# Relative attention's constants: token products as rounded passes over split row halves

**Profiler page.** How to read it: one execution, slowest core, us unless ns; L and a number is a source line. 1 busy time by engine, 2 the same in 40 slices (tenths; PEclk the granted TensorE clock), 3 DMA queues, 4 the chain that set the end, 5 groups by cost and what they waited for, 6 DMA issues and landing times. The chain is left out here.

```text
span 2984.0 us, 44686 instructions
## 1 busy us (share of the span) xinstructions
PE 2553.8 (86%) x16776; PEld 1466.0 (49%) x16776; DVE 1854.2 (62%) x3645; ACT 1308.9 (44%) x2520; POOL 448.2 (15%) x1172
## 2 busy tenths in 40 slices
PE   5678898898988578875876999999999999999567
PEld 4345566666665334434444555555555555555343
DVE  3645555555553578865775666666666666666444
ACT  0213444444444146662332555555555555555434
POOL 0233333333333212221000000000000000000000
PEclk9999999999999579996995999999999999999779
DMA  0370331132300232200000000000000000000000
GB/s 30 124 155 6 51 51 24 28 51 51 51 1 1 47 45 33 33 1 26 1 1 9 1 1 1 1 1 1 1 1 1 1 1 1 1 1 1 1 18 13
DMA packets 25405, 64.64 MB, mean 22 GB/s; under 512 B 12905, under 2 KB 13868, under 8 KB 20044
## 3 DMA queue, kind: packets, MB, share of 16 engines
q1 hardware_dynamic: 25196, 61.79, 10.6%
HBM read 30.13 MB, written 9.44 MB: 13 GB/s over the span
## 5 line engine op out<-in xcount | busy, mean ns | idle before, releaser
L1132 DVE TENSOR_REDUCE wide_part<-psum 128x1 f32<-128x512 f32 x1024 | 656.9, 683 | 104.6 <-PE psum L1115 99.0
L432 ACT ACTIVATE wide_probs<-psum 128x512 f32<-128x512 f32 x1024 | 528.6, 604 | 399.1 <-PE psum L1127 373.5
L399 PE MATMUL psum<-wide_probs,X 128*64 128x512 f32 x2048 | 495.7, 605 | 0.0
L959 DVE TENSOR_REDUCE relative_part<-psum 128x1 f32<-128x512 f32 x360 | 233.0, 686 | 119.0 <-PE psum L931 61.0
L1115 PE MATMUL psum<-XH,wide_QH 64*128 64x512 f32 x1024 | 240.8, 463 | 28.8 <-DVE wide_part L1132 28.1
L399 PEld LDWEIGHTS psum<-wide_probs,X 128*64 128x64 f32 x2048 | 124.2, 136 | 230.0 <-issue 148.8
L530 POOL TENSOR_TENSOR H<-H,wide_scaled 128x256 f32<-128x256 f32 x64 | 47.0, 734 | 1181.5 <-DVE wide_scaled L471 1181.5
L1123 PE MATMUL psum<-wide_QH,XH 64*128 64x512 f32 x512 | 201.4, 393 | 0.0
L1122 PE MATMUL psum<-wide_QH,XH 64*128 64x512 f32 x512 | 201.4, 393 | 0.0
L1126 PE MATMUL psum<-wide_QH,XL 64*128 64x512 f32 x512 | 200.7, 392 | 0.0
L1127 PE MATMUL psum<-wide_QH,XL 64*128 64x512 f32 x512 | 200.5, 392 | 0.0
(11 more groups left out here) (308 smaller groups left out, 5157.3 us busy)
## 6 DMA issues: line engine op xcount, KB each, us to landing
rel_L<-turned SPq DMA_DIRECT2D x32, 512.0 KB, 12.1
turned<-rconst_staged SPq DMA_DIRECT2D x32, 256.0 KB, 2.4
rel_Q<-rel_R SPq DMA_DIRECT2D x48, 128.0 KB, 5.5
rel_K<-rel_R SPq DMA_DIRECT2D x48, 128.0 KB, 6.3
causal_Q<-turned SPq DMA_DIRECT2D x42, 128.0 KB, 5.3
causal_K<-turned SPq DMA_DIRECT2D x18, 128.0 KB, 6.3
ids<-tokens_dram SPq DMA_DIRECT2D x1, 2048.0 KB
rconst_turn<-rel_turn_dram SPq DMA_DIRECT2D x1, 2048.0 KB, 10.5
```

The source lines that it names most:

```text
L399: last = nc.tensor.matmul(m.bank(O_BANK)[g * W:(g + 1) * W, seen:], ops.values_of(i.g, i.y * GROUP + r), probs[(i.cycle * GROUP + r) % AHE ...
L432: nc.scalar.activation(probs[n % AHEAD][:, seen:], m.bank(S0 + n % SBANKS)[:, seen:], ACT.Exp).then_inc(exp_done, 1)
L959: return nc.vector.tensor_reduce(out, bank, axis=AX.X, op=ALU.max)
L1132: ops.maximum = lambda i, r, bank, out: nc.vector.tensor_reduce(out, bank, axis=AX.X, op=ALU.max)
```

**Starting point.**

| what | value |
|---|---|
| median of 3 executions | 2989.07 us (2987.51 to 2994.81) |
| profiled execution, its own time | 2985.76 us |
| its span in the trace | 2984.0 us |
| this function in the trace: first product, last split's end | 98.1 us, 191.0 us |
| period of one block of 512 tokens | 10.98 us |
| first work of the attention behind it | 195.0 us |
| TensorE, VectorE, ScalarE, POOL busy, 102 to 190 us | 86.5, 48.7, 22.3, 29.3 us |
| granted TensorE clock in that stretch | 1.00 of full |

**Task.**

```python
x = (inputs - mu) / jnp.sqrt(var + LN_EPS) * ln_gamma + ln_beta
q = (x @ Wq + bq).reshape(B, S, H, dh)          # B 2, S 2048, H 4, dh 16
k = (x @ Wk + bk).reshape(B, S, H, dh)
v = (x @ Wv + bv).reshape(B, S, H, dh)
p = (pe @ Wpos).reshape(S, H, dh)
content_score = jnp.einsum('bshd,bthd->bhst', q + u_bias, k)
pos_score = rel_shift(jnp.einsum('bshd,thd->bhst', q + v_bias, p))
attn = jax.nn.softmax((content_score + pos_score) / 8, axis=-1)
```

**Patch.** The transposed tokens now fill 128 rows: POOL writes each token tile twice side by side, so that the transpose gives two copies; ScalarE rounds both to F32R, and VectorE replaces rows 64 to 127 by what the rounding left. Weights are repeated on both row halves and split into a rounded tile and a rest, so a product is two rounded passes, and a third, over 34 rows with ones, adds the bias. The combined position weights come from twice as many products and are split on VectorE. The value bias is added by VectorE as it keeps V. The second summand of the rotation has one buffer instead of two. Three more tiles are loaded ahead of the first product.

```diff
@@ -716,33 +716,43 @@
...
-    K, PER, NB, PAIRS = D + 2, BANK // P, N // BANK, 2
+    PER, NB, PAIRS = BANK // P, N // BANK, 2
+    BR, HB = 34, P + 34
     with ExitStack() as c:
-        wqk, wv = m.sbuf(tag + "_wqk", [K, P], F32, c), m.sbuf(tag + "_wv", [K, D], F32, c)
-        by_head, places = m.sbuf(tag + "_by_head", [32, 4 * K], F32, c), m.sbuf(tag + "_places", [32, 4 * P], F32, c)
-        comb = m.sbuf(tag + "_comb", [K, 4 * P], F32, c)
-        scale, bout = m.sbuf(tag + "_scale", [P, 1], F32, c), m.sbuf(tag + "_bout", [P, D], F32, c)
+        wqk, wv = ([m.sbuf(f"{tag}_{n}{k}", [P, w], (F32, F32R, F32R)[k], c) for k in range(3)] for n, w in (("wqk", P), ("wv", D)))
+        comb = [m.sbuf(f"{tag}_comb{k}", [P, 4 * P], F32R, c) for k in range(2)]
+        bias_qk, bias = m.sbuf(tag + "_bias_qk", [BR, P], F32, c), m.sbuf(tag + "_bias", [BR, 5 * P], F32R, c)
+        ones = m.sbuf(tag + "_ones", [BR, BANK], F32R, c)
+        scale, bout, bv = m.sbuf(tag + "_scale", [P, 1], F32, c), m.sbuf(tag + "_bout", [P, D], F32, c), m.sbuf(tag + "_bv", [P, D], F32, c)
         turn = m.sbuf(tag + "_turn", [P, 2 * S], F32, c)
-        XT = [m.sbuf(f"{tag}_XT{k}", [K, BANK], F32, c) for k in range(2)]
-        products = [[m.sbuf(f"{tag}_products{p}{k}", [P, 2 * BANK], F32, c) for k in range(2)] for p in range(PAIRS)]
+        twice = m.sbuf(tag + "_twice", [P, BANK], F32, c)
+        XS = [m.sbuf(f"{tag}_XS{k}", [P, BANK], F32R, c) for k in range(2)]
...
+        LOADS = ((wqk[0][:], "rel_qk"), (wv[0][:], "rel_v"), (by_head, "rel_by_head"), (by_bias, "rel_by_bias"), (places, "rel_places"),
+                 (scale[:], "rel_scale"), (bias_qk[:], "rel_bias"), (bout[:], "rel_bout"), (bv[:], "rel_bv"), (C[:], "rel_out"),
+                 (masks[:], "rel_masks"))
 
         @block.sync
         def _(sp):
-            for tile, name in ((wqk[:], "rel_qk"), (wv[:], "rel_v"), (by_head[:], "rel_by_head"), (places[:], "rel_places"),
-                               (scale[:], "rel_scale"), (bout[:], "rel_bout"), (C[:], "rel_out"), (masks[:], "rel_masks")):
-                source = a[name].partition_broadcast(P) if name == "rel_bout" else a[name]
+            for tile, name in LOADS:
+                source = a[name].partition_broadcast(P) if name in ("rel_bout", "rel_bv") else a[name]
...
+            def double(k):
+                if k:
+                    pool.wait_ge(transposed, k)
+                one = X[:, k * PER * D:(k + 1) * PER * D].rearrange("p (t d) -> p t d", t=PER)
+                nc.gpsimd.tensor_copy(twice[:].rearrange("p (t r d) -> p t r d", t=PER, r=2), bcast(one, [P, PER, 2, D], 2)).then_inc(doubled, 1)
+
+            double(0)
+            nc.gpsimd.memset(ones[:].bitcast(F32), 1.0).then_inc(ready, 1)
+            double(1)
             nc.gpsimd.memset(V[:, :, :, :, 16:17], 1.0)
             nc.gpsimd.memset(V[:, :, :, :, 17:32], 0.0)
             for k in range(NB):
+                if k + 2 < NB:
+                    double(k + 2)
...
             for h in range(4):
-                last = nc.tensor.matmul(m.bank(7)[0:K, h * P:(h + 1) * P], by_head[:, h * K:(h + 1) * K],
-                                        places[:, h * P:(h + 1) * P], start=True, stop=True)
+                own = slice(h * P, (h + 1) * P)
+                nc.tensor.matmul(m.bank(7)[:, own], by_head[:, own], places[:, own], start=True, stop=True)
+                last = nc.tensor.matmul(m.bank(6)[0:BR, own], by_bias[:, h * BR:(h + 1) * BR], places[:, own], start=True, stop=True)
             last.then_inc(combined, 1)
             for k in range(NB + 1):
                 if k < NB:
+                    pe.wait_ge(doubled, k + 1)
                     if k >= 2:
-                        pe.wait_ge(copied, k - 1)
+                        pe.wait_ge(split_X, k - 1)
                     if k == 1:
-                        pe.wait_ge(comb_kept, PAIRS)
+                        pe.wait_ge(comb_rest, 2)
                     for j in range(PER):
-                        t = k * PER + j
-                        last = nc.tensor.transpose(m.bank(7 * (k % 2))[0:D, j * P:(j + 1) * P], X[:, t * D:(t + 1) * D], m.ident[:])
+                        last = nc.tensor.transpose(m.bank(7 * (k % 2))[:, j * P:(j + 1) * P], twice[:, j * P:(j + 1) * P], m.ident[:])
                     last.then_inc(transposed, 1)
                 k -= 1
                 if k < 0:
                     continue
-                pe.wait_ge(ones_in, 2)
-                pe.wait_ge(copied, k + 1)
+                pe.wait_ge(ready, 1)
+                pe.wait_ge(biased, 4)
+                pe.wait_ge(split_X, k + 1)
                 if k:
                     pe.wait_ge(split_R, k)
-                nc.tensor.matmul(m.bank(1), wqk[:], XT[k % 2][:], start=True, stop=True).then_inc(made_R, 1)
-                pe.wait_ge(comb_kept, PAIRS)
+                for w in wqk[1:]:
+                    nc.tensor.matmul(m.bank(1), w[:], XS[k % 2][:], start=w is wqk[1], stop=False)
+                nc.tensor.matmul(m.bank(1), bias[:, 0:P], ones[:], start=False, stop=True).then_inc(made_R, 1)
+                pe.wait_ge(comb_rest, 2)
                 for p in range(PAIRS):
                     if k:
                         pe.wait_ge(multiplied, 4 * (k - 1) + 2 * (p + 1))
                     for r in range(2):
                         n = 2 * p + r
-                        nc.tensor.matmul(m.bank(2 + n), comb[:, n * P:(n + 1) * P], XT[k % 2][:], start=True,
-                                         stop=True).then_inc(made, 1)
+                        for w in comb:
+                            nc.tensor.matmul(m.bank(2 + n), w[:, n * P:(n + 1) * P], XS[k % 2][:], start=w is comb[0], stop=False)
+                        nc.tensor.matmul(m.bank(2 + n), bias[:, (n + 1) * P:(n + 2) * P], ones[:], start=False, stop=True).then_inc(made, 1)
                 if k:
                     pe.wait_ge(kept_v, k)
                 for j in range(PER):
-                    last = nc.tensor.matmul(m.bank(6)[:, j * D:(j + 1) * D], XT[k % 2][:, j * P:(j + 1) * P], wv[:],
-                                            start=True, stop=True)
+                    for w in wv[1:]:
+                        last = nc.tensor.matmul(m.bank(6)[:, j * D:(j + 1) * D], XS[k % 2][:, j * P:(j + 1) * P], w[:], start=w is wv[1],
+                                                stop=w is wv[2])
...
+            for p in range(PAIRS):
+                nc.scalar.activation(by_place(bias[:, P:])[:, p], by_pair(m.bank(6)[0:BR, :])[:, p], ACT.Copy).then_inc(comb_kept, 1)
             for k in range(NB + 1):
                 if k < NB:
                     act.wait_ge(transposed, k + 1)
                     if k >= 2:
                         act.wait_ge(valued, k - 1)
-                    nc.scalar.activation(XT[k % 2][0:D, :], m.bank(7 * (k % 2))[0:D, :], ACT.Copy).then_inc(copied, 1)
+                    nc.scalar.activation(XS[k % 2][:], m.bank(7 * (k % 2)), ACT.Copy).then_inc(copied, 1)
...
-            for t in XT:
-                nc.vector.memset(t[D:K, :], 1.0).then_inc(ones_in, 1)
-            dve.wait_ge(loaded, 16 * 8)
+            dve.wait_ge(loaded, 16 * len(LOADS))
+            for w in (wqk, wv):
+                nc.vector.tensor_copy(w[1][:], w[0][:]).then_inc(biased, 1)
+            nc.vector.tensor_copy(bias[:, 0:P], bias_qk[:]).then_inc(biased, 1)
+            dve.wait_ge(biased, 3)
+            for w in (wqk, wv):
+                nc.vector.tensor_tensor(w[2][:], w[0][:], w[1][:].bitcast(F32), ALU.subtract)
+            nc.vector.tensor_tensor(bias[32:BR, 0:P], bias_qk[32:BR, :], bias[32:BR, 0:P].bitcast(F32), ALU.subtract).then_inc(biased, 1)
+            dve.wait_ge(comb_kept, 2 * PAIRS)
+            by_place = lambda t: t.rearrange("k (q s h d) -> k q s h d", q=2, s=2, h=2)
+            by_pair = lambda t: t.rearrange("k (q h s d) -> k q s h d", q=2, h=2, s=2)
+            for p in range(PAIRS):
+                nc.vector.tensor_tensor(by_place(comb[1][:])[:, p], by_pair(m.bank(7))[:, p], by_place(comb[0][:])[:, p].bitcast(F32),
+                                        ALU.subtract)
+                last = nc.vector.tensor_tensor(by_place(bias[32:BR, P:])[:, p], by_pair(m.bank(6)[32:BR, :])[:, p],
+                                               by_place(bias[32:BR, P:])[:, p].bitcast(F32), ALU.subtract)
+                last.then_inc(comb_rest, 1)
+
+            def split_tokens(k):
+                dve.wait_ge(copied, k + 1)
+                nc.vector.tensor_tensor(XS[k % 2][D:P, :], m.bank(7 * (k % 2))[D:P, :], XS[k % 2][D:P, :].bitcast(F32),
+                                        ALU.subtract).then_inc(split_X, 1)
+
+            split_tokens(0)
             nc.vector.tensor_tensor(tiles(m.H), tiles(m.H), bcast(bout[:], [P, NT, D], 1), ALU.add)
+            split_tokens(1)
...
+                        dve.wait_ge(summed, 2 * (k - 1) + p + 1)
                     for r in range(2):
```

(79 more changed lines are left out.)

**Forecast.** TensorE was taken to bind the blocks before, a VectorE, POOL and ScalarE chain after. Block 3 stored 3 us later and a tail 7 us shorter gave -4 us: 2985 us, 2974 to 2992 in 8 of 10.

**Effect.** The kernel now needs 0.53% more time.

Five executions of each kernel:

| | median of 5 | range | ratio to the kernel before |
|---|---|---|---|
| before | 2987.54 us | 2987.27 to 2994.81 | |
| changed | 3006.25 us | 3001.12 to 3007.43 | 1.0053, 95% interval 1.0040 to 1.0066 |

A forecast was written before the change was run, and what follows sets the result against it.

The forecast's parts named there:

- TensorE binds before the change: In the constants' blocks: five products are ten full-precision passes on TensorE, 8.8 us of a period of 10.98.
- Fifteen rounded passes cost at most 6.1 us a block: TensorE, five products of a block: priced at a recorded 0.41 us per pass, at most 6.1 us.
- forecast 6 to 9: TensorE's whole need per block after the change, with transposes and values: 6 to 9 us.
- nearer 3.2: The predictor's own estimate for a block's fifteen rounded passes on TensorE, in us, below the stated bound of 6.1.
- A chain through VectorE, POOL and ScalarE then sets the period, 7.2 us: After the change, last product, add, rounding, copy, splits, next R and four products set the block period, about 7.2 us.
- Memsets and table splits come on the path: VectorE: four memsets ahead of block 1 add 8.6 us; the two table splits about 4.2 us each.
- The prologue costs 2 us: Ahead of the blocks, three loads, twice the combining products and six splits add about 2 us.
- Block 3 leaves at 151, and block 4's stores come back 29.4 us after it: Block 3 stored at 151 instead of 147.8; ScalarE's buffer returns 29.4 us later, a distance expected to stay.
- The tail shrinks from 13.7 to 7 us, the whole gain of the sum: From the buffer's return to the last split's end: 13.7 us before, 7 after; this minus 7 outweighs plus 3.
- The way to lose that was named, costly doubling copies on POOL,: POOL's copies cost as much as its adds, in the chain: block 10 us, total 2994 us; chance of slower 0.06.

**Why the prediction was wrong.**

The prediction was 2985 us, a gain of 4; the change cost 12.0 to 19.7 us (interval of the ratio).

**The main cause: bias passes over 34 rows between passes over 128.** Each product became two passes over 128 rows and a bias pass over 34. At each change between the two, the weight load started together with its pass: that of the bias pass, 0.28 us long, at 109.76 us, and the next pass started 0.72 us later instead of 0.43. With the padded bias the load started at 109.06 us, 0.42 ahead of its pass. A product took 1.87 us instead of 1.28, more than the 1.71 us of the full-precision product that it replaced (two passes 0.853 us apart). A block took 11.84 us on TensorE instead of 10.98, and the way from the first product to the attention 7.2 us longer. With the bias tile padded with zeros to 128 rows, and nothing else changed, a product took 1.28 us, the attention began at 196.6 instead of 207.25 us, and the kernel took 2990.9 us, 0.0 to 0.23% over the kernel before. With the 34-row passes kept but put first in the block, the attention began at 198.9.

Point by point:

- *TensorE binds before the change.* Right: it was 86.5 of 88 us busy. It also binds after it, 93.5 of 95 us, which was the miss.
- *Fifteen rounded passes cost at most 6.1 us a block, by a recorded 0.41 us each.* This step failed. They cost five times 1.87 us, 9.4, and TensorE needed 11.84 us a block instead of the forecast 6 to 9. The 0.41 was taken for a bound, but it is a mean from a later stage whose granted clock was 1.00 from 1700 to 2800 us, and each pass of that group stands behind one of its own shape. In the constants passes of 512 columns were 0.43 us apart at best until the pace rose: with the bias passes left out, eight rounded passes of one shape took 3.41 us. The bare loads added 0.59 us per product. The "nearer 3.2" is an estimate of 0.21 us a pass; the closest starts read in the constants were 0.23 apart, in part of the run with the padded bias. The granted clock column was no warning: it read 1.00 in the changed kernel, at the same starts of passes that were recorded at 0.50 behind the dense passes. In the kernel before, the same pass took 0.63 us at 1607 us, where the granted clock was 0.50 (1600 to 1620 us), and 0.40 us in most of that stage:

```profile
1607.10 0.63 PE L1102 MATMUL psum<-XL,wide_A 128*128 128x512 f32 x1
...
2747.49 0.40 PE L1102 MATMUL psum<-XL,wide_A 128*128 128x512 f32 x1
```

- *The clock level alone is not the cause.* At a recorded clock of 0.50, with every pass over 128 rows, a product took 1.28 us, so by estimate five take 6.4 us and a block 8.9 with transposes and values, under the 10.98 of before (worked out from 1.28 and the changed kernel's 11.84). In the run with the padded bias the clock also rose for part of the blocks (1.00 from 112 to 121 us); how much of the 10.6 us by which the attention began earlier is owed to that was not measured apart.
- *A chain through VectorE, POOL and ScalarE then sets the period, 7.2 us.* Never reached in the changed kernel. With the padded bias it was: VectorE's last products of two blocks, with no memset or table split between, started 7.21 us apart.
- *Memsets and table splits come on the path.* Covered by TensorE in the changed kernel, all but 0.7 us (block 3 began 12.57 us behind block 2 instead of 11.84; the memsets stand ahead of block 2, counted from 0, and not of block 1). With the bias over 128 rows block 2's products ended 16.0 us behind block 1's (124.9 and 140.9), 8.8 over the chain where 8.6 were forecast, and block 4's 11.2 behind block 3's, 4.0 over it where 4.2 were.
- *The prologue costs 2 us.* It cost 4.9. The combining products, which also alternate, between 128 and 34 columns, took from 97.66 to 102.81 us, 5.2 us against 1.9, with loads that start with their passes (98.38 and 98.94 us); their splits and rounding follow on the path. No run took this apart.
- *Block 3 leaves at 151, and block 4's stores come back 29.4 us after it.* Block 3 left at 156.6; with the bias over 128 rows at 151.6. That is near the forecast in part by luck: the prologue was then 5.3 us longer instead of 2, and the blocks made up for most of it. ScalarE then waited 15.3 us for the store and got the buffer 33.3 us after block 3; before the change it was 177.30 - 147.83 = 29.5, not 29.4. So even a fast TensorE ends here: behind the stores that stand in the queue after the operand loads.
- *The tail shrinks from 13.7 to 7 us, the whole gain of the sum.* It stayed at 13.2 in the changed kernel (190.3 to 203.5), where TensorE still set the pace of the last block; with the bias over 128 rows it took 8.3 (184.9 to 193.3).
- *The way to lose that was named, costly doubling copies on POOL,* was not the one. Behind block 0 they took 0.61 to 1.07 us in the changed kernel, an add 1.26.

On weight loads the traces show this. Between passes over 128 rows a load started 0.42 to 0.43 us ahead of its pass, and passes with a new weight tile each were 0.43 us apart (0.23 and 0.23 at the faster pace). Between 34 and 128 rows, either way, the load started with its pass, in the changed kernel with 0.72 us from the bias pass to the next. Between 66 and 128 rows, in the kernel before, it started 0.21 us ahead. And in the combining products of the changed kernel, 32 rows throughout but 128 and 34 columns of weights in turn, it started with its pass. So the cause is narrower than the change of the row count that the expectations name; what tells 34 beside 128 from 66 beside 128 no run shows.

Of the loss, 12.1 us stand in the trace when the attention begins. The medians say 18.7. With the old kernel merely held back until 207.1 us at that place, by memsets of an idle tile, its executions took 2999.5 to 3005.5 us, a ratio of 1.0044 (1.0030 to 1.0058) against the changed kernel's 1.0053 (1.0040 to 1.0066). So a late start alone can account for most of the loss. The later clock periods differ between the two (granted clock from 1364 to 1370 us: 1.00 held back, 0.50 in the changed kernel); whether a part of the rest comes from them is not shown by these runs.

**What to carry to other kernels.**

Price a TensorE pass by the spacing of passes in the stretch that is changed, at its clock level (here 0.43 us for 512 columns at a recorded 0.50 and 0.23 at 1.00) and with the shapes it will stand among, and not by a recorded duration from elsewhere. Here a bias pass over 34 rows between passes over 128 made each product 0.59 us longer than the same pass padded with zeros to the shape of its neighbours; grouped with its like, at 34 rows, it cost about 0.49 instead of 0.72. Where a change relieves the binding engine, follow what binds next to its end: here a prologue 5.3 us longer, a 7.2 us chain with memsets in its way, and behind it a store waiting in a queue left nothing to gain even with the padded bias.

**What the runs showed of the hardware.**

- A pass over 34 rows between passes over 128 (same 128 columns of weights, 512 moving columns): 0.72 us to the next pass, its weight load starting with it (109.76 us, changed kernel); five such passes in a row took 2.43 us, 0.49 each.
- Passes over 128 rows behind each other: the weight load started 0.42 us ahead of its pass, a product of three took 1.28 us (padded bias). Transposes over 128 rows beside products over 66: loads 0.21 us ahead (kernel before).
- The clock column read 1.00 over the constants of the changed kernel, and 0.50 in the run with 56 dense passes put ahead of them, at the same starts of passes (1.15 and 0.72 us).
- With the bias padded to 128 rows, passes 0.43 us apart, the pace doubled to 0.23 us within the first block (about 111.7 us); the granted clock was 1.00 from 112 to 121 us and 0.50 from 122 to 128. With 34-row passes among the others behind the dense passes TensorE was 97% busy for 97 us, 103 to 200, at a granted clock of 0.50.
